# Moving the bias copies of q and k behind the exponentials in ScalarE's order

## The diff under test

In ScalarE's tick the two `parts_hi` blocks move from ahead of `exps` to behind `exps`, `probs_hi`, both `normalise` calls, the `xT_hi` copy and the `negmax_hi` copy. Their ticks, operands and semaphores are the same.

```diff
@@ -851,12 +851,6 @@
                         act.wait_ge(wt_ps, 3)
                         act.wait_ge(bq_ps, 1)
                         act.wait_ge(filled, 6)
-                    b, r = due(t, QP + 2)
-                    if r == 0:
-                        parts_hi(b, 0, MA, q_ps, qf, q_written, q_hi)
-                    b, r = due(t, KP + 2)
-                    if r == 0:
-                        parts_hi(b, 1, MB, k_ps, kf, k_written, k_hi)
                     b, r = due(t, EX)
                     if b >= 0:
                         exps(b, r)
@@ -886,6 +880,12 @@
                         if b:
                             act.wait_ge(m_in, 32 * b)
                         A.activation(mT[0][:], MB[0:H, 0, :], ACT.Copy, scale=-1.0).then_inc(m_hi, 1)
+                    b, r = due(t, QP + 2)
+                    if r == 0:
+                        parts_hi(b, 0, MA, q_ps, qf, q_written, q_hi)
+                    b, r = due(t, KP + 2)
+                    if r == 0:
+                        parts_hi(b, 1, MB, k_ps, kf, k_written, k_hi)
                     b, r = due(t, VP_ + 3)
                     if r == 0:
                         act.wait_ge(v_sum, b + 1)
```

## The program it belongs to

```python
h = _L0_tok_ref(x, ...)                 # 16 x 256 x 256
h = h + _L0_attn_ref(_layernorm(h), Wq, bq, Wk, bk, Wv, bv)
h = h + _L0_ffn_ref(_layernorm(h), router_w1, router_w2, w1, w2, w3)

def _L0_attn_ref(x, Wq, bq, Wk, bk, Wv, bv):
    q = jnp.einsum('bse,hde->bshd', x, Wq) + bq
    k = jnp.einsum('bse,hde->bshd', x, Wk) + bk
    v = jnp.einsum('bse,hde->bshd', x, Wv) + bv
    scores = (jnp.einsum('bqhd,bkhd->bhqk', q, k) + mask) * inv_scale
    attn = jax.nn.softmax(scores, axis=-1)
    out = jnp.einsum('bhqk,bkhd->bqhd', attn, v)
```

## Where the time went without the edit

| | |
|---|---|
| median of 3 runs | 1076.27 us (1075.75 to 1078.18) |
| profiled execution | 1075.75 us, span 1074.0 us |
| PE busy | 974.0 us (91%) |
| VectorE (DVE) busy | 661.5 us (62%) |
| ScalarE (ACT) busy | 624.7 us (58%) |
| GpSimd (POOL) busy | 725.5 us (68%) |
| mean granted TensorE clock | 0.973 |

### Its profile

How to read it: one execution, slowest core, us unless ns; L and a number is a source line. 1 busy time by engine, 2 the same in 40 slices (tenths; PEclk the granted TensorE clock), 3 DMA queues, 4 the chain that set the end, 5 groups by cost and what they waited for, 6 DMA issues and landing times.

```text
span 1074.0 us, 19514 instructions
## 1 busy us (share of the span) xinstructions
PE 974.0 (91%) x6966; PEld 818.0 (76%) x6966; DVE 661.5 (62%) x1618; ACT 624.7 (58%) x1212; POOL 725.5 (68%) x708
## 2 busy tenths in 40 slices
PE   3568989999999898868999999999999999999996
PEld 1356767777777786646888898988888888889895
DVE  5678899999999675676535444444545454535341
ACT  2132788888888987893545445454545454545442
POOL 5633589888988787983775656565756665756544
PEclk9988999999999898989999999999999999999998
DMA  3098688888876776313446455554544555455433
GB/s 98 10 183 141 112 149 156 144 145 140 155 138 120 122 149 89 101 37 112 103 70 156 83 120 99 118 84 113 108 111 87 113 108 109 88 112 107 72 49 40
DMA packets 103833, 116.92 MB, mean 109 GB/s; under 512 B 11380, under 2 KB 91448, under 8 KB 103736
## 3 DMA queue, kind: packets, MB, share of 16 engines
q1 hardware_dynamic: 77344, 81.04, 35.7%
q0 software_dynamic: 24576, 33.57, 19.4%
q10 hardware_dynamic: 1816, 1.06, 0.3%
HBM read 73.16 MB, written 41.94 MB: 107 GB/s over the span
## 4 chain that ended last, share of the span: by engine, by line
PE 50%; POOL 1%; DVE 1%; issue 1%; ACT 0%; DMA 0%; POOLq 0%; DVEq 0%
PE y_ps L1421 16%; PE gate_ps L1399 16%; PE value_ps L1399 16%; PE xT_ps L1382 2%; POOL out L1354 1%; POOL x_rows L1344 0%; DVE hidden_lo L1503 0%; DMA x_rows<-normed_scratch,slot_row 0%; DVE xg_lo L1499 0%; DVE top_index_f L1534 0%; DVE top_index L126 0%; DVE hidden L1513 0%; ACT L1464 0%; DVE top L122 0%; DVE work L128 0%
## 5 line engine op out<-in xcount | busy, mean ns | idle before, releaser
L1354 POOL DMA_INDIRECT out<-y_rows,slot_row x128 | 205.1, 1602 | 174.8 <-ACT y_rows L1457 145.0
L1513 DVE TENSOR_TENSOR hidden<-silu_g,value_ps 128x512 f32<-128x512 f32 x128 | 87.9, 687 | 294.3 <-PE value_ps L1399 160.6
L338 POOL TENSOR_TENSOR probs_k<-probs_full,probs_k 128x512 f16<-128x512 f32 x192 | 221.2, 1160 | 47.2 <-ACT probs_k L786 45.2
L1464 ACT ACTIVATE silu_g<-gate_ps 128x512 f32<-128x512 f32 x128 | 76.5, 598 | 271.4 <-PE gate_ps L1399 271.4
L1344 POOL DMA_INDIRECT x_rows<-normed_scratch,slot_row x124 | 136.9, 1104 | 43.0 <-issue 37.2
L779 ACT ACTIVATE probs_full<-scoresT_ps,log 128x512 f32<-128x512 f32 x192 | 130.9, 682 | 47.8 <-PE scoresT_ps L578 41.3
L1421 PE MATMUL y_ps<-w_hi,hidden_hi 128*128 128x256 f32 x512 | 144.8, 283 | 1.2 <-DVE hidden_lo L1503 1.1
L1421 PE MATMUL y_ps<-w_hi,hidden_lo 128*128 128x256 f32 x512 | 144.5, 282 | 0.0
L1421 PE MATMUL y_ps<-w_lo,hidden_hi 128*128 128x256 f32 x512 | 144.4, 282 | 0.0
L786 ACT ACTIVATE probs_k<-probs_full 128x512 f16<-128x512 f32 x192 | 119.8, 624 | 0.0
L1399 PE MATMUL gate_ps<-xg_hi,w_hi 128*128 128x512 f32 x256 | 103.2, 403 | 1.7 <-DVE xg_lo L1499 1.7
(11 more groups left out here) (253 smaller groups left out, 2386.9 us busy)
## 6 DMA issues: line engine op xcount, KB each, us to landing
w_raw<-in_L_ffn_w SPq DMA_DIRECT2D x48, 512.0 KB, 4.1
q_stack<-q_scratch SPq DMA_DIRECT2D x96, 128.0 KB, 4.9
k_stack<-k_scratch SPq DMA_DIRECT2D x96, 128.0 KB, 7.7
x_rows<-in_x SPq DMA_DIRECT2D x16, 256.0 KB, 3.1
q_scratch<-q_hi SPq DMA_DIRECT2D x16, 256.0 KB, 2.2
q_scratch<-q_lo SPq DMA_DIRECT2D x16, 256.0 KB, 2.7
k_scratch<-k_hi SPq DMA_DIRECT2D x16, 256.0 KB, 2.2
k_scratch<-k_lo SPq DMA_DIRECT2D x16, 256.0 KB, 3.1
```

Source lines behind the costliest of these rows:

```text
L338: G.tensor_tensor(probs(b, 1, n), pf[N % 4][:].rearrange("p (a q) -> p a q", a=4 if n % 3 == 2 else 2), probs(b, 0, n), ALU.subtract).then ...
L1354: G.indirect_dma_start(out=rows, out_offset=bass.IndirectOffsetOnAxis(ap=sel.idx[:, c, j, e:e + 1], axis=0), in_=ys[U % 2][:, j, :], in_of ...
L1464: A.activation(sg[ft % 2][:], GP[ft % 2][:], ACT.Silu).then_inc(silu_done, 1)
L1513: V.tensor_tensor(hf[ft % 2][:], sg[ft % 2][:], VP[ft % 2][:], ALU.mult).then_inc(hf_done, 1)
```

## On the chip

The kernel now needs 1.2% more time.

The changed kernel takes 1089.53 us (median of 4 runs, 1089.15 to 1090.31), beside 1076.01 us for the kernel before in the same session: ratio 1.0124, 95% interval 1.0107 to 1.0140. It is slower by about 13.5 us; the prediction had said 1090 us.

The account below looks back on a forecast made before the run. The prediction took VectorE and TensorE together as the bound, busy 94.06 and 94.17 of 100 us in steady attention. Twelve batches at 1.2 us gave +14 us, hence 1090 us, range 1078 to 1106 us.

Parts of the forecast that it names:

- waits of VectorE at `q_lo`: Steady attention stage: q_hi ends at about 301.1 us instead of 298.2 us, so VectorE's q_lo waits about 1.3 us.
- at `k_lo` of up to 2.3 us: VectorE's wait at k: about 1.3 us of exp and copy ahead of k_hi, ScalarE about 1 us late from q.
- the expert stage would hand the delay on: Expert stage behind attention: a serial stage of TensorE that passes the delay on; no separate size given.
- the sum: Whole loss: 12 batches times an estimated 1.2 us a batch, +14 us.
- the batches that meet running exponentials: Batches 4 to 15, twelve of them, each taken to lose 1.2 us.
- the hole: ScalarE ahead of the exponential: the q copy at 297.32 us fills the wait for scores ending at 298.00 us.
- ScalarE would come late to k from it: ScalarE at k_hi: itself about 1 us late from q, adding to VectorE's wait at k.
- q's price: Cost of moving the q copies: VectorE's q_lo waits about 1.3 us with every row maximum behind it.
- k's delay: k_lo began straight after k_hi, which now has about 1.3 us of exp and copy ahead of it.
- some idle time: VectorE's roughly 6% to give away, some 1.4 us in a batch, absorbs part; 1.2 us a batch is left.
- the way to the other side: Exponential behind k_hi starts 0.8 us earlier, GpSimd's and TensorE's waits shrink: 12 x 0.4 us back, 1071 us; faster 0.1.

## Looking back

### Why the prediction's time was right, and which of its steps were not

**The main cause.** The change removes no work. It makes ScalarE's copies of q and k arrive later, and VectorE, which takes its instructions in a fixed order, stands still: it idles 1.17 us at `q_lo` and 1.44 us at `k_lo` (the rests that it computes from the copies) in every full batch. The Trainium skill (Trainium Architecture — The Big Picture, Inside one NeuronCore) says that the engines run their own instruction streams and meet only at semaphores; the trace agrees, with the two waits beside it. A batch takes 25.54 us instead of 23.98 us. Over eight full batches that is 12.4 us of the 13.5 us measured (1076.01 to 1089.53 us). Two things set the amount. The q copies had filled a hole of 0.73 us in which ScalarE waits ahead of an exponential; taken out of it, they cost 0.71 us a batch (1082.49 us with q alone moved). The late k copy holds VectorE at `k_lo`, which costs 0.87 us a batch with k alone moved (1085.32 us) and 0.85 us on top of the q move.

**Right: direction, time and place.** The prediction said 1090 us, slower with a chance of 0.76, by waits of VectorE at `q_lo` of about 1.3 us (1.17 measured) and at `k_lo` of up to 2.3 us (1.44 measured), and that the expert stage would hand the delay on. It did: its first SiLU starts 12.2 us later. That the total came out at 1090 us beside 1089.53 us is in part luck, as the next points show.

**Mis-sized twice, in opposite directions: the sum.** It was 12 batches times 1.2 us = 14 us. The loss is 1.55 us a batch, 29% more, but over 8 batches, from 4 to 12, a third fewer. (Batches are told apart by `v_rest`, an operation that VectorE does once in each.) The next batch loses another 1.39 us (22.89 us before, 24.28 us after), and what follows gives 0.6 us back: from `v_rest` of batch 12 to the first SiLU of the experts the kernel before takes 162.36 us and the changed one 163.19 us, 0.8 us more in all. There VectorE has room: the kernel before keeps it busy for 27.11 of the 40 us from 360 us on, against 94.06 of 100 us in the steady stretch. The prediction counted the batches that meet running exponentials; nearly all of the loss fell where VectorE was full. That the room is the reason fits these numbers, and no run tried it by itself.

**Wrong: what sets the price of q.** The prediction saw the hole, and that ScalarE would come late to k from it, but put q's price first on the wait at `q_lo`. With the q copies directly behind the exponential, `q_lo` waits not at all, and the batch is as slow (24.70 us). With the q copies late and the normalisation put in their old place, `q_lo` still waits 0.34 us, and the batch is as fast as before (23.87 us; 1071.56 us in all, ratio 0.9968, interval 0.9951 to 0.9985). What counts is that ScalarE has 0.73 us in which it waits for the exponential's scores, and behind them no break up to the row synthesis's input (a matmul of the wavelet stage) and `k_hi`. Work placed in the hole cost nothing here; taken out of it, it was paid in full (0.73 us of hole, 0.71 us of price). With the q copies directly behind the exponential the only new wait of VectorE is 0.78 us at `k_lo`, so there the hole is paid at k. With the q copies moved all the way the trace has 1.17 us at `q_lo` and 0.34 us at `k_lo`, and VectorE's waits for scores shrink from 0.64 to 0.17 us at the row maximum ahead of `k_lo`; no run splits the 0.71 us between them.

**Missed: a second term in the price of k.** The prediction let k's delay pass into VectorE one to one, less some idle time. The delay does pass, but a shorter wait at `k_lo` (0.64 us instead of 1.15 us, with the k copies directly behind the exponential) cost more, 1.11 us a batch against 0.87 us. Behind `k_lo` lies a 128x2 operation, the layer norm's shift, with both inputs in SBUF. Where it starts inside a GpSimd operation, it ends within 0.03 us of that operation's end. On time, it ends with the first of two GpSimd operations that follow each other; begun 0.6 or 1.1 us late, with the second, and so takes 0.96 or 0.23 us instead of 0.43 us. With one factor read from PSUM it takes 0.16 us inside such an operation, and the price of moving k directly behind the exponential falls from 1.11 to 0.57 us a batch. The Trainium skill (SBUF — State Buffer, Who interferes with whom) says that a VectorE instruction with two SBUF inputs contends with a GpSimd instruction that reads SBUF, over ports that only one of them can hold, and that one with at most one SBUF input, outside the 2-port modes, does not contend; the traces agree, with 0.23 to 0.96 us against 0.16 us. In the fully changed kernel VectorE is later still, past both GpSimd operations: the shift takes 0.16 us there. Against q alone moved, the wait at `k_lo` grows by 1.10 us and the shift gives back 0.26 us, which makes 0.84 us, beside 0.85 us measured. So it is a coincidence of two different sums that the q part and the k part, 0.71 and 0.87 us, add up to nearly the 1.55 us of the whole.

**Did not happen: the way to the other side.** Exponentials that start earlier for k were to shorten GpSimd's waits. GpSimd's idle time ahead of its probability rests grew instead, from 47.2 us to 63.7 us over the span. With k alone moved the exponential behind `k_hi` did start 0.7 us earlier, measured from the row maximum ahead of `k_lo`, and the batch lost 0.87 us all the same.

**Left open.** The first batches gain: `v_rest` of batch 3 starts at 116.56 us after the change and at 120.94 us before, and by batch 4 that gain has shrunk to 1.0 us. It is there too with q alone moved (116.46 us), and not with k alone moved (120.48 us) or with q directly behind the exponential (120.25 us); what causes it was not tried. In the fully changed kernel, moving `k_lo` behind the column synthesis (VectorE's work on the row synthesis's result) costs 4.1 us in these same batches, and that stays open too. How much the early normalisation gains by itself, with the q copies in their old place, was not run either.

### What to carry to other kernels

In a pipeline of engines with fixed orders, look for the hole ahead of a wait and ask what stands in it. Moving that work behind the wait can cost the hole even if nobody waits for its result, and other work put in its place can give it back; so price a move first by the engine's own next break, and only then by the waits for the moved result. Count the batches in which the waiting engine is full. And where a small VectorE operation has two SBUF inputs beside a busy GpSimd, look at which GpSimd operation it will end with: being late by 0.6 us cost more here than being late by 1.1 us.

### What the runs showed of the hardware

In the steady batches a VectorE operation on 128x2 elements with both inputs in SBUF took anything from 0.16 to 1.00 us by where it fell in GpSimd's sequence, and when it took 0.20 us or more it ended within 0.03 us of a GpSimd operation's end. Its neighbour in the code (L993), of the same size but with one input in PSUM, took 0.14 to 0.15 us in the steady batches of every trace. Reading one factor from PSUM in both layer norms, at the price of one more operation of about 0.15 us each, took the otherwise unchanged kernel from 23.98 to 23.78 us a batch and to 1074.73 us beside 1076.08 us, a ratio of 0.9984 (0.9970 to 0.9998): a small gain, whose interval ends just short of 1.
